# The expert stage of a graph layer in groups of four tiles instead of two

**Trace summary.** The page is one execution under the profiler, slowest core; times in us unless marked ns, Lnnn a source line. Parts: engine busy times, 40 slices in busy tenths (PEclk is TensorE's granted clock), DMA queues, the critical chain, the costliest instruction groups (busy, mean ns, idle before and its releaser), DMA issues.

```text
span 3268.0 us, 50634 instructions
## 1 busy us (share of the span) xinstructions
PE 1493.4 (46%) x10150; PEld 1324.2 (41%) x10150; DVE 2168.7 (66%) x5787; ACT 1655.9 (51%) x5203; POOL 1673.6 (51%) x1738
## 2 busy tenths in 40 slices
PE   5211211222222122222100000287799999999999
PEld 4111111111111111111000000276699999999999
DVE  6555655655555577777755555598677777777776
ACT  3344444444554567666644444334755555555554
POOL 6577777777777777777777777674100000000000
PEclk9555555555555555555555555699799999999999
DMA  7566666666666666666666666433100000000000
GB/s 212 175 224 224 221 223 222 232 228 221 225 226 229 219 224 223 221 221 220 226 213 208 208 215 216 131 61 73 42 8 6 10 6 6 6 6 10 6 6 9
DMA packets 176571, 479.09 MB, mean 147 GB/s; under 512 B 41816, under 2 KB 99256, under 8 KB 151432
## 3 DMA queue, kind: packets, MB, share of 16 engines
q1 hardware_dynamic: 112312, 358.07, 28.6%
q0 software_dynamic: 60720, 119.54, 15.8%
q10 hardware_dynamic: 3488, 0.86, 0.1%
HBM read 153.71 MB, written 324.64 MB: 146 GB/s over the span
## 4 chain that ended last, share of the span: by engine, by line
PE 32%; POOL 26%; issue 17%; DMA 13%; ACT 5%; DVE 5%; POOLq 0%; ACTq 0%; DVEq 0%; SPq 0%
POOL R L565 25%; PE bank L1065 18%; DMA R<-scratch_table,iw 12%; PE bank L1082 9%; PE bank L1019 3%; DVE AUX L1477 3%; ACT bank L665 2%; POOL R L546 1%; ACT bank L664 1%; PE bank L1091 1%; PE bank L1105 1%; DVE R L1345 1%; DMA scratch_table<-TB 0%; DVE R L1342 0%; ACT TB L764 0%
## 5 line engine op out<-in xcount | busy, mean ns | idle before, releaser
L565 POOL DMA_INDIRECT R<-scratch_table,iw x1568 | 1481.9, 945 | 477.8 <-issue 448.6
L1342 DVE SCALAR_TENSOR_TENSOR R<-R,AUX,bank 128x128 f32<-128x128 f32 x1568 | 538.5, 343 | 745.6 <-ACT bank L665 723.3
L664 ACT ACTIVATE bank<-R 128x128 f32<-128x128 f32 x1568 | 425.3, 271 | 855.0 <-DMA R<-scratch_table,iw 848.4
L1345 DVE SCALAR_TENSOR_TENSOR R<-R,AUX,bank 128x256 f32<-128x256 f32 x1568 | 744.0, 474 | 0.0
L793 ACT ACTIVATE TB<-bank,bnb,bns 128x256 f32<-128x256 f32 (+1 forms) x800 | 401.6, 555 | 390.4 <-PE bank L1065 383.0
L665 ACT ACTIVATE bank<-R 128x128 f32<-128x128 f32 x1568 | 552.4, 352 | 0.0
L920 PE MATMUL bank<-AUX 128*128 128x224 f32 (+2 forms) x588 | 235.4, 565 | 621.4 <-DVE CB L1360 385.4
L920 PEld LDWEIGHTS bank<-AUX 128*128 128x128 f32 x588 | 161.5, 329 | 680.8 <-issue 434.7
L1577 DVE CAST TB_rounded<-TB 128x512 fp32r<-128x512 f32 (+1 forms) x400 | 167.2, 418 | 222.8 <-ACT TB L793 222.3
L1065 PE MATMUL bank<-TB_rounded,R_rounded 128*128 128x256 f32 (+1 forms) x1600 | 292.7, 285 | 2.6 <-issue 2.6
L1065 PE MATMUL bank<-CB_rounded,R_rounded 128*128 128x256 f32 (+1 forms) x1600 | 287.7, 282 | 3.2 <-ACT TB L793 2.7
(11 more groups left out here) (277 smaller groups left out, 2655.0 us busy)
## 6 DMA issues: line engine op xcount, KB each, us to landing
scratch_sums<-R SPq DMA_DIRECT2D x196, 1024.0 KB, 5.4
scratch_maxes<-R SPq DMA_DIRECT2D x196, 512.0 KB, 3.0
R<-scratch_table,iw POOLq DMA_INDIRECT x1568, 4.5
AUX<-scratch_xt SPq DMA_DIRECT2D x147, 128.0 KB
scratch_xt<-AUX SPq DMA_DIRECT2D x49, 128.0 KB
X<-in_x SPq DMA_DIRECT2D x3, 2048.0 KB, 16.2
out_y<-TB SPq DMA_DIRECT2D x24, 256.0 KB, 2.1
AUX<-in_L_ffn_W SPq DMA_DIRECT2D x4, 1024.0 KB, 9.2
```

The costliest lines, as they stand in the source:

```text
L565: pool.indirect_dma_start(out=ring[:, u, 0:RW], out_offset=None, in_=tbl[:, :], in_offset=bass.IndirectOffsetOnAxis(ap=iw[:, u:u + 1], axi ...
L664: act.activation(pair[u % PR][:, 0:BF], ring[:, u, 0:BF], ACT.Copy)
L1342: v.scalar_tensor_tensor(out=stm[:, u, :], in0=stm[:, pv, :], scalar=neg[:, bass.ds(w * U + u, 1)], in1=pair[u % PR][:, 0:BF], op0=ALU.add ...
L1345: v.scalar_tensor_tensor(out=sts[:, u, :].rearrange("p (a b) -> p a b", a=2), in0=sts[:, pv, :].rearrange("p (a b) -> p a b", a=2), scalar ...
```

**Starting point.**

| what | value |
| --- | --- |
| median of three runs (lowest to highest) | 3284.02 us (3269.07 to 3288.67) |
| the profiled execution, and its span | 3269.71 us, 3268.0 us |
| busy over the span: PE, DVE, ACT, POOL | 1493.4, 2168.7, 1655.9, 1673.6 us |
| 2400 to 3200 us, each 200 us: PE / DVE / ACT busy | 200.0 / 146 to 149 / 106 to 107 us |
| the same: granted TensorE clock | 1.00 |
| 2330 to 2340 us: PE busy, granted clock | 6.93 of 10 us, 0.54 |
| 2342 to 2352 us: PE busy, granted clock | 10.00 of 10 us, 1.00 |

**Task.**

```python
xn = layernorm(x)                               # (6250, 256)
w = softmax(mean(xn[None], axis=0) @ Wr + br)   # router: (6250, 8), the mean is over one batch
h = relu(bn1(einsum('fd,edh->feh', xn, W1) + b1))   # 8 experts, 256 -> 256
h = relu(bn2(einsum('feh,ehk->fek', h, W2) + b2))   # 256 -> 256
y = einsum('feh,ehd->fed', h, Wo) + bo              # 256 -> 256
x = x + einsum('fed,fe->fd', y, w)
```

**Change tried.** A group now holds four tiles (512 columns); the first, the twelfth and the thirteenth group hold three. Both hidden layers have one buffer instead of two, and the wait for a buffer to be read moves from ScalarE to VectorE. The router's upper and lower weights stream in one matmul, and the router's matmuls of a group are put at several places between the layers. The router's weights on the outputs are split in parts too, stacked over the partitions with parts of the biases, so that the bias term takes one matmul a tile. The sums go into X in place, and layer 3 and the additions work by halves of a group. The last tile's gathers take 106 rows. The start of the stage and the normalisation ahead of it are placed anew to fit.

```diff
-GT = 2
+GT = 4
 GN = GT * P
-GROUPS = NT // GT
+GROUPS = 12
+EDGE = (NT - (GROUPS - 2) * GT) // 3 * P
+HALF = GT // 2
...
+def tile0(g):
+    if isinstance(g, int) and g == 0:
+        return 0
+    if isinstance(g, int) and g == GROUPS:
+        return NT - EDGE // P
+    return g * GT + (EDGE // P - GT)
+
+
+def halves(w):
+    return [(p, p * HALF, min(HALF, w // P - p * HALF)) for p in range(2)]
...
-        HB = 2 * 2 * KD * GN
-        hid = [TBH[:, l * HB:(l + 1) * HB].rearrange("p (b q f) -> p b q f", b=2, q=2) for l in range(2)]
+        HB = 2 * KD * GN
+        hid = [TBH[:, l * HB:(l + 1) * HB].rearrange("p (q f) -> p q f", q=2) for l in range(2)]
...
+            def store(g, w):
+
+                sp.wait_ge(expert_added, (g + 1) * (2 * ROUNDS) + ACC_START)
+                t0, n = tile0(g), w // P
+                if isinstance(g, int) and g == GROUPS:
+                    n -= 1
+                    sp.dma_start(y[(NT - 1) * P:N, :], X3[0:LAST, NT - 1, :]).then_inc(output_stored, 16)
+                sp.dma_start(y[bass.ds(t0 * P, n * P), :].rearrange("(s p) d -> p s d", p=P), X3[:, bass.ds(t0, n), :]).then_inc(output_stored, 16)
...
+                R = P if i < NT - 1 else LAST
+                g, at = got[0:R, i % GR, :], bass.IndirectOffsetOnAxis(ap=pos[0:R, i:i + 1], axis=0)
...
+            pool.wait_ge(own_copied, NT)
+            pool.memset(as_f32(TABSH[0:BK, 0:GN + D]), 0.0).then_inc(constants_made, 1)
...
-                if l == 0:
-                    act.wait_ge(layer2_made, q * 2 + (L_START - 2))
-                else:
-
-                    act.wait_ge(layer3_made, g * (ROUNDS * GT) + e * GT + (GT if e >= 2 else 0) + L3_START - 2 * GT)
...
-                        act.activation(wT[:, 0:w], bank[7][0:EX, 0:w], ACT.Copy).then_inc(router_copied, 1)
-                    if e == 2 and w_next:
+                        act.activation(wT[0:EX, 0:w], bank[7][0:EX, 0:w], ACT.Copy)
+                        act.activation(wT[64:64 + EX, 0:w], bank[7][0:EX, 0:w], ACT.Copy).then_inc(router_parts_made, 1)
...
-                rhs = xg[:, gb, :, :] if l == 0 else hid[0][:, e % 2, :, :]
+                rhs = xg[:, gb, :, :] if l == 0 else hid[0]
...
-                ng = w // P
-                h2 = hid[1][:, e % 2, :, :]
-                for s in range(ng):
-
-                    pe.wait_ge(expert_added, g * (ROUNDS * GT) + ((e - 1 if e else -2) * GT + s + 1 + ACC_START))
-                    for wp, xp in PARTS:
+                for p, s0, n in halves(w):
+
+                    pe.wait_ge(expert_added, g * (2 * ROUNDS) + ((e - 1 if e else -2) * 2 + p + 1 + ACC_START))
+                    for s in range(s0, s0 + n):
+                        for wp, xp in PARTS:
+                            for k in range(KD):
+                                mm = pe.matmul(bank[4 + p][:, (s - s0) * D:(s - s0 + 1) * D], hid[1][:, xp, k * w + s * P:k * w + (s + 1) * P], EWP[2][wp][:, e, k, :],
+                                               start=(wp == 0 and xp == 0 and k == 0), stop=(xp == 1 and k == KD - 1))
+                    mm.then_inc(layer3_made, 1)
+
+            def router(g, gb, w, tiles):
+                for s in tiles:
+                    for xp in range(2):
                         for k in range(KD):
-                            mm = pe.matmul(bank[4 + s][:, 0:D], h2[:, xp, k * w + s * P:k * w + (s + 1) * P], EWP[2][wp][:, e, k, :],
-                                           start=(wp == 0 and xp == 0 and k == 0), stop=(xp == 1 and k == KD - 1))
-                    mm.then_inc(layer3_made, 1 if ng == GT else GT)
-
-            def router(g, gb, w):
-                pe.wait_ge(router_copied, g + 1)
-                for s in range(w // P):
-                    for wp, xp in PARTS:
-                        for k in range(KD):
-                            mm = pe.matmul(bank[7][:, s * EX:(s + 1) * EX], xg[:, gb, xp, k * w + s * P:k * w + (s + 1) * P], wrp[:, wp, k, :],
-                                           start=(wp == 0 and xp == 0 and k == 0), stop=(xp == 1 and k == KD - 1))
-                mm.then_inc(logits_made, 1)
-
-            def weights_out(g, gb, w):
+                            to = bank[7][:, s * 2 * EX:(s + 1) * 2 * EX].rearrange("p (q e) -> p q e", q=2)
+                            mm = pe.matmul(to[:, 0:2 - xp, :], xg[:, gb, xp, k * w + s * P:k * w + (s + 1) * P], wrp[:, 0:2 - xp, k, :],
+                                           start=(xp == 0 and k == 0), stop=(xp == 1 and k == KD - 1))
+                    if s == w // P - 1:
+                        mm.then_inc(logits_made, 1)
+
+            def weights_out(g, gb, w, w_before):
                 pe.wait_ge(router_made, g + 1)
+                if w_before:
+                    pe.wait_ge(expert_added, g * (2 * ROUNDS) + ACC_START)
                 for s in range(w // P):
                     mm = pe.transpose(bank[7][0:EX, s * P:(s + 1) * P], wsm[:, gb, s, :], ident[:, :])
                 mm.then_inc(router_turned, 1)
-            def bias_round(g, w):
-                pe.wait_ge(router_copied, g + 2)
-                ng = w // P
-                for s in range(ng):
-                    pe.matmul(bank[6][:, s * D:(s + 1) * D], wT[:, s * P:(s + 1) * P], bo[:, :],
-                              start=True, stop=True).then_inc(layer3_made, 1 if ng == GT else GT)
+            def bias_round(g, w, more=True):
+                if isinstance(g, int) and g == 0:
+                    pe.wait_ge(weights_lower_made[2], 2)
+                pe.wait_ge(router_parts_made, g * 2 + 4)
+                if more:
+                    pe.wait_ge(logits_shifted, g + 2)
+                for p, s0, n in halves(w):
+                    for s in range(n):
+                        mm = pe.matmul(bank[6 + p][:, s * D:(s + 1) * D], wT[:, (s0 + s) * P:(s0 + s + 1) * P], bo3, start=True, stop=True)
+                    mm.then_inc(layer3_made, 1)
...
+                    if e == 0:
+                        router(g, gb, w, range(1 if not w_before else 3, w // P))
                     layer(1, g, e, gb, w)
+                    if e == EX - 1 and w_next:
+                        router(g + 1, 1 - gb, w_next, range(1, 2))
                     if e == 0 and w_before:
                         layer3(g - 1, EX - 1, w_before)
                     if e == 2:
-                        weights_out(g, gb, w)
+                        weights_out(g, gb, w, w_before)
                     if e == 5 and w_next:
-                        front_turn(g + 1, w_next)
+                        front_turn(g + 1, 0, w_next)
                     if e > 0:
                         layer3(g, e - 1, w)
+                    if e == 5 and w_next:
+                        front_turn(g + 1, 1, w_next)
+                    if e == EX - 1 and w_next:
+                        router(g + 1, 1 - gb, w_next, range(2, 3))
...
+            first(0, 0, EDGE)
+            group(0, 0, EDGE, 0, GN)
+            group(1, 1, GN, EDGE, GN)
+            group(2, 0, GN, GN, GN)
+            with pe.Fori(1, GROUPS // 2 - 2) as i:
                 group(i * 2 + 1, 1, GN, GN, GN)
                 group(i * 2 + 2, 0, GN, GN, GN)
-            group(GROUPS - 1, 1, GN, GN, P)
-            group(GROUPS, 0, P, GN, 0)
-            layer3(GROUPS, EX - 1, P)
-            bias_round(GROUPS, P)
+            group(GROUPS - 3, 1, GN, GN, GN)
+            group(GROUPS - 2, 0, GN, GN, EDGE)
+            group(GROUPS - 1, 1, EDGE, GN, EDGE)
+            group(GROUPS, 0, EDGE, EDGE, 0)
+            layer3(GROUPS, EX - 1, EDGE)
+            bias_round(GROUPS, EDGE, False)
...
+            def router_lower(g, w):
+                v.wait_ge(router_parts_made, g * 2 + 3)
+                v.tensor_tensor(wT[32:32 + EX, 0:w], bank[7][0:EX, 0:w], as_f32(wT[0:EX, 0:w]), ALU.subtract).then_inc(router_parts_made, 1)
+
+            def bias_parts():
+                v.wait_ge(constants_made, CONST + 1)
+                v.tensor_copy(bo3[32:32 + EX, :], bo[:, :])
+                ch(v.tensor_copy(bo3[0:EX, :], bo[:, :]))
+                v.tensor_tensor(bo3[64:64 + EX, :], bo[:, :], as_f32(bo3[0:EX, :]), ALU.subtract).then_inc(weights_lower_made[2], 1)
+
             def split(l, g, e, w):
 
+                if l == 0:
+                    v.wait_ge(layer2_made, g * (2 * EX) + (2 * e + L_START))
+                else:
+                    v.wait_ge(layer3_made, g * (2 * ROUNDS) + ((e - 1 if e else -2) * 2 + 2 + L3_START))
                 v.wait_ge((layer1_copied, layer2_copied)[l], g * (2 * EX) + (2 * e + 2 + KD))
-                v.tensor_copy(hid[l][:, e % 2, 0, 0:KD * w], hf[:, l, 0:KD * w]).then_inc(hidden_upper_made[l], 1)
+                v.sem_inc(waits_carried, 1)
+                v.tensor_copy(hid[l][:, 0, 0:KD * w], hf[:, l, 0:KD * w]).then_inc(hidden_upper_made[l], 1)
                 v.wait_ge(hidden_upper_made[l], g * EX + (e + 1))
```

(190 more changed lines are left out.)

82 lines of the change are left out of this document (34 added, 48 removed).

**Effect.** The kernel now needs 1.6% less time.

The changed kernel takes 3220.52 us (median of four runs, 3218.55 to 3224.53), the kernel before 3277.14 us in the same comparison; the ratio is 0.9841, with a 95% interval of 0.9816 to 0.9866. All of it comes from the expert stage. Up to 2280 us both kernels do the same work at the same times.

A forecast was written before the change was run, and what follows sets the result against it. The prediction took TensorE's matmuls to bound the expert stage; savings of 48, 11, 10, 10 and 20 us sum to 99 us, less some 13 us for fills, so 86 us less: 3198 us, range 3170 to 3238 us.

The forecast's parts named there:

- TensorE sets the time: Expert stage, from about 2340 us: TensorE never rests, so the stage costs the sum of its matmuls; VectorE and ScalarE have time to spare.
- faster by clearly over 1%: Whole kernel: 86 us less expected; chance of faster by over 1% 0.90, within 1% 0.06, slower by over 1% 0.04.
- the single buffers would do no harm: Expert rounds: TensorE has slack for single hidden-layer buffers; a round takes TensorE about 8 us, VectorE about 6.4 us.
- The strongest objection: Expert rounds: TensorE waits 2.2 us for a doubled split in each of 104, giving about 3415 us; slower by over 1% 0.04.
- the price of the wide matmul: Layers in groups of four tiles: 512 columns take about 0.214 instead of 0.239 us for two of 256; ten groups give 48 us.
- the groups of three tiles: Three groups of three tiles: 0.160 instead of 0.179 us, 192 matmuls each, giving 11 us.
- The bias: Bias term of each tile: from 0.53 us to one matmul of about 0.12 us, giving 20 us.
- The router: Router of each tile: from six to four matmuls of 0.103 us, giving 10 us for 49 tiles.
- The last tile's 10 us: Last tile of the expert stage: no longer alone at 0.110 us a matmul, giving 10 us.
- the 13 us set against the gain for wider fills: Stage's start, end and around group changes: wider pipeline fills cost some 13 us.

**Why the prediction was right or wrong.**

The main cause of the outcome: the expert stage is a chain of TensorE's matmuls nearly without a gap, and the change makes that chain shorter, from 74.96 to 70.9 us for four tiles. With 256-column matmuls, the unrounded bias and the six-matmul router put back together, the kernel took 3256.8 us, so these three are worth 36.3 of the 49 us between the kernel before and the changed one (3269.6 and 3220.5 us). Put back one at a time they cost 13.3 us (width), 16.4 us (bias) and 13.9 us (router); that is more in sum because in each of these three runs TensorE's clock fell in the last layer 3 of the stage, and two stops of TensorE, at the turns of its loop, cost 5.7 to 7.2 us instead of 5.3 us; with all three put back neither was so. The other 12.8 us come with the larger groups, among them the last three tiles: they take 69.7 instead of 77.6 us now that no tile stands alone, and 71.7 us with the three parts put back. How much the single buffers, the sums in place and the new order of the work give or cost was not measured one by one.

That TensorE sets the time, and that the change is faster by clearly over 1%, was right. Between 2400 and 3100 us of the changed kernel TensorE is busy 696 of 700 us and waits for no other engine.

The forecast that the single buffers would do no harm held in the stage, and by the margin that was argued. The strongest objection was that TensorE would wait for a doubled split in each of 104 rounds. A widened split takes 1.92 us, and VectorE needs about 2 x 1.92 + 4 x 0.48 = 5.8 us of a round of 8.4 us; it waited 183 us for TensorE between 2400 and 3100 us, never the reverse. Only behind the last round, where no other work is left to put between, does TensorE wait for VectorE, twice for 2.65 us.

The step that failed is the price of the wide matmul. The prediction took the pace at the lower clock, 256 columns in 0.21 us, as the price of the columns alone, halved the price of a column for the full clock, and so gave 512 columns 0.214 us and the ten groups 48 us. At the full clock 512 columns took 0.232 us in the stage, and the gain was 10 to 13 us. With TensorE alone at work behind the stage they took 0.230 us, with a quarter of the weights 0.232 us, and with two-byte operands 0.216 us: it is the stream of four-byte columns that does not run at the clock's pace, and a pace measured at the lower clock does not show that. The same error is in the groups of three tiles: 384 columns were to cost 0.160 us and cost 0.175 us (4.19 us for 24), so some 2 us came instead of 11 us.

The other terms were nearly right. The bias fell from 0.53 to 0.12 us a tile, 20 us for 49 tiles as forecast; put back alone it cost 16.4 us, as four tiles in a row cost 0.43 us each and not 0.53 us. The router, forecast at 10 us, fell from 0.62 to 0.34 us a tile, 14 us, since its four matmuls in a row cost 0.085 us each and not 0.103 us. The last tile's 10 us came: layers 1 and 2 of the last three tiles took 192 x (0.120 + 0.110) = 44 us before and 192 x 0.175 = 34 us now. Of the 13 us set against the gain for wider fills, the end of the stage shows 4.6 us (11.7 us off TensorE's work instead of 7.1 us); 5.3 us more went into two stops of TensorE, which the prediction did not have. By these estimates from the traces, 13 + 2 + 10 + 14 + 20 = 59 us, less 10 us, make the 49 us measured, where 99 us less 13 us, 86 us, were forecast.

The time, 3220.5 us, is 22 us above the forecast 3198 us and inside its range, and that is in part luck: the gain came 37 us too small, and the kernel before took 3270 us in its trace and not the 3284 us from which the forecast was counted.

**What to carry to other kernels.**

Where one engine is busy without a gap, its busy share cannot show a gain: measure the distance between the same place in two successive groups, and price each term by it. Before widening a matmul, take its price at that width, in that format and at that clock; here it scaled almost with the columns above 256 (0.120 to 0.230 us), so widening was worth 3% of those matmuls, while fewer matmuls of 8 and 16 columns (0.085 to 0.103 us each, however few the columns) and a bias product in the rounded format (0.12 instead of 0.53 us a tile) gave more. A second buffer can be given up where the program order already puts other work of the busy engine between the last reading and the next, as here, where TensorE did not wait for VectorE between 2400 and 3100 us. Before single undos are added up, look at the granted clock behind each idle time of the busy engine: here the clock fell in some runs and not in others, and the sum came out 7 us too large.

**What the hardware showed that was not expected.**

Operands of four bytes in the rounded format stream more slowly than two-byte ones at the full clock (0.230 against 0.216 us for 512 columns). At the lower level, 1.2 GHz, their 256 columns took 0.21 us, a column in each cycle, so the format costs nothing there.

A short stop can cost more than its length. Twice, 143 us apart, which is the length of one turn of TensorE's loop (two groups), TensorE stood still for 1.6 and 2.0 us with "issue" as the only reason shown. Chain and windows of the changed kernel, the first stop and then those around the second:

```profile
2671.91 1.55 issue
```

```profile
2815.01 0.34 PE bank L1111 x4
2815.35 1.96 issue
2817.31 4.29 PE bank L1086 x12
2821.60 0.65 PE bank L1111 x4
```

```profile
2800.00:2815.00 15.00, 15.00 (x96) 13.41 (x94) 9.09 (x14) 5.45 (x8) 0.00 (x0) 1.00 0.01 2
2815.00:2820.00 5.00, 3.04 (x14) 2.46 (x13) 3.49 (x6) 0.00 (x0) 0.00 (x0) 0.87 0.02 5
2820.00:2824.00 4.00, 4.00 (x16) 3.29 (x16) 0.00 (x0) 1.55 (x2) 0.00 (x0) 0.73 0.01 2
```

Behind the second stop the granted clock fell from 1.00 to 0.73, part of the stretch at the lower of the two levels (0.50 from 2819 to 2821 us), and 12 matmuls took 4.29 instead of 2.89 us. The stop of 2.0 us thus cost about 3.7 us (1.96 + 1.40 + 0.31). Behind the first the clock stayed at 1.00, and the group lasted only 1.7 us longer than others. The same holds for an idle time of 2.67 us at the stage's end: the clock behind it was 1.00 in the changed kernel, and 0.55 to 0.57 in the three runs with one part undone.

That the stops fall on the loop's turn suggests the fetching of the program. The kernels with parts undone stop there too, for 1.7 to 2.2 us; the queue of instructions moved a packet of 0.02 MB less than 2 us ahead of either stop, while in the kernel before, which does not stop, it moved nothing from 2700 to 3180 us. No run tested it.
